# Second graph convolution: b2 is added to the rows of x on GpSimd, not by matmuls with a column of ones

### Which function is being tuned?

```python
# x is (50000, 256); src, dst are (50000,), sorted by dst
def sage_conv(x, src, tgt, W_l, b, W_r):
    agg = segment_sum(x[src], tgt) / maximum(count, 1.0)[:, None]
    return agg @ W_l + b + x @ W_r

h = relu(sage_conv(layernorm(x), src, dst, W1_l, b1, W1_r))
x = x + sage_conv(h, src, dst, W2_l, b2, W2_r)
# then a feed-forward on the 24,999 rows that a router picks, rows of layernorm(x),
# and x = x + layernorm(x) + what it adds to those rows
```

### Which lines change?

GpSimd loads b2 as a row on 125 partitions. After the gathers for group g it waits for the rows of x of group g - 2 and adds b2 to them in place, one instruction over the four tiles; it counts `xb`. VectorE waits for `xb` where it waited for the load of x. `dense` of the second convolution gets no bias, so its first product of a tile starts the accumulation. The waits for the constants count one load more, and GpSimd has such a wait too.

```diff
+        b2_row = sb("b2_row", [R, D])
...
+            gp.dma_start(b2_row[:, :], b2.rearrange("(a d) -> a d", a=1).broadcast_to([R, D])).then_inc(q["bias_ld"], 16)
...
+            pool.wait_ge(q["bias_ld"], 16 * 7)
             pool.wait_ge(q["blk_idx"], 1)
...
+            def bias_b(g, s, turn):
+                pool.wait_ge(b[f"x{s}"], 32 * (turn + 1))
+                gp.tensor_tensor(X[0:R, s], X[0:R, s], b2_row[:, None, :].broadcast_to([R, TN, D]), ALU.add).then_inc(b["xb"], 1)
+
             for g in range(4):
                 gather_h(g, g % 2, g < 2)
+                if g >= 2:
+                    bias_b(g - 2, g % 2, 0)
             with pool.Fori(2, NG // 2) as i:
                 for s in range(2):
                     gather_h(2 * i + s, s, False)
+                    bias_b(2 * i + (s - 2), s, i - 1)
+            for s in range(2):
+                bias_b(NG - 2 + s, s, NG // 2 - 1)
...
             def x1_b(g, s, turn, spread=False):
                 dve.wait_ge(b["D"], g + 1)
-                dve.wait_ge(b[f"x{s}"], 32 * (turn + 1))
+                dve.wait_ge(b["xb"], g + 1)
...
-                dense(s, 0, "w2l", "w2r", b["D"], asked)
+                dense(s, None, "w2l", "w2r", b["D"], asked)
```

More of the change, by code:

```diff
@@ L171, in gnn_ffn_kernel @@
         fa, fb = sems("fa_", fix_names), sems("fb_", fix_names)
-        b = sems("b_", "h0 h1 x0 x1 ga0 ga1 st0 st1 idx S Sw T A D hi lo x1s stats aggr sqrt rstd nmr dot prod tab base")
+        b = sems("b_", "xb h0 h1 x0 x1 ga0 ga1 st0 st1 idx S Sw T A D hi lo x1s stats aggr sqrt rstd nmr dot prod tab base")
         c = sems("c_", "step counted total cand octs over8 over rest_in stat_out max8 tab8 idx sidx g0 g1 sc0 sc1 "
@@ L638, in _ @@
             after(v.tensor_copy(stat[:, :, 0].bitcast(i32), src_i), q["rec_done"])
-            dve.wait_ge(q["bias_ld"], 16 * 6)
+            dve.wait_ge(q["bias_ld"], 16 * 7)
             dve.wait_ge(q["w1r"], 1)
```

### What did one profiled run look like?

How to read it: one execution, slowest core, us unless ns; L and a number is a source line. 1 busy time by engine, 2 the same in 40 slices (tenths; PEclk the granted TensorE clock), 3 DMA queues, 4 the chain that set the end, 5 groups by cost and what they waited for, 6 DMA issues and landing times.

```text
span 3115.8 us, 76806 instructions
## 1 busy us (share of the span) xinstructions
PE 3010.6 (97%) x23436; PEld 2905.3 (93%) x23437; DVE 2341.6 (75%) x7803; ACT 1940.2 (62%) x3933; POOL 2052.9 (66%) x2341
## 2 busy tenths in 40 slices
PE   2999999999998999999999998999999999999998
PEld 2999999999998999999999988898999999989997
DVE  7888888888875999999999987876555555555543
ACT  2988888888884666666666655444544445445443
POOL 5666666666645565656666555777777777777873
PEclk9999999999999999999999999999999999999999
DMA  5777777777766888888888873211222112222220
GB/s 136 189 194 191 194 195 194 195 194 194 192 175 176 239 238 235 241 235 241 232 240 237 238 215 89 51 42 41 48 42 46 41 40 47 43 45 51 45 50 22
DMA packets 471653, 448.14 MB, mean 144 GB/s; under 512 B 172093, under 2 KB 426780, under 8 KB 471574
## 3 DMA queue, kind: packets, MB, share of 16 engines
q1 hardware_dynamic: 341574, 259.34, 29.9%
q0 software_dynamic: 127600, 184.74, 24.8%
q10 hardware_dynamic: 2400, 3.15, 0.3%
HBM read 316.97 MB, written 130.37 MB: 144 GB/s over the span
## 4 chain that ended last, share of the span: by engine, by line
PE 76%; POOL 11%; issue 8%; DVE 2%; DMA 1%; ACT 1%; SPq 1%; POOLq 0%; DVEq 0%; ACTq 0%
PE ps L1514 15%; PE ps L1516 15%; PE ps L1515 15%; PE ps L1528 14%; PE ps L1521 6%; POOL sb_HB L422 4%; PE ps L1668 3%; PE ps L1669 3%; PE ps L1670 3%; POOL sb_SG L422 2%; POOL result L504 2%; POOL rest_rows L511 2%; PE ps L1543 2%; POOL sb_pool_scrap L386 0%; POOL sb_G L422 0%
## 5 line engine op out<-in xcount | busy, mean ns | idle before, releaser
L422 POOL DMA_INDIRECT sb_G<-hidden,sb_idx x500 | 522.8, 1046 | 215.8 <-issue 174.8
L422 POOL DMA_INDIRECT sb_G<-in_x,sb_idx x500 | 523.3, 1047 | 175.4 <-issue 175.1
L714 DVE TENSOR_TENSOR sb_U<-ps,sb_U 128x500 fp32r<-128x500 f32 x800 | 501.7, 670 | 179.9 <-ACT sb_U L1282 179.0
L1282 ACT ACTIVATE sb_U<-ps 128x500 fp32r<-128x500 f32 x800 | 436.3, 587 | 264.3 <-PE ps L1528 200.9
L1528 PE MATMUL ps<-sb_S,sb_G 128*128 128x100 f32 x4000 | 483.2, 277 | 36.2 <-ACT sb_G L1301 21.6
L1528 PEld LDWEIGHTS ps<-sb_S,sb_G 128*128 128x128 f32 x4000 | 470.6, 195 | 37.8 <-issue 20.1
L1161 DVE TENSOR_TENSOR sb_U<-sb_GL,sb_U 128x500 fp32r<-128x500 f32 x408 | 277.5, 682 | 268.6 <-ACT sb_U L1447 266.1
L1514 PE MATMUL ps<-sb_f_hi,sb_U 128*125 128x256 f32 x1632 | 464.5, 285 | 8.0 <-DVE sb_U L1161 7.7
L1515 PE MATMUL ps<-sb_f_lo,sb_U 128*125 128x256 f32 x1632 | 460.0, 282 | 0.0
L1516 PE MATMUL ps<-sb_f_hi,sb_U 128*125 128x256 f32 x1632 | 459.3, 281 | 0.0
L1446 ACT ACTIVATE sb_GL<-ps,sb_fb_col 128x500 f32<-128x500 f32 x408 | 277.4, 680 | 230.8 <-PE ps L1670 185.4
(11 more groups left out here) (303 smaller groups left out, 8719.1 us busy)
## 6 DMA issues: line engine op xcount, KB each, us to landing
sb_X<-in_x SPq DMA_DIRECT2D x200, 448.0 KB
hidden<-sb_O SPq DMA_DIRECT2D x100, 448.0 KB
sb_X<-hidden SPq DMA_DIRECT2D x100, 448.0 KB
result<-sb_O SPq DMA_DIRECT2D x100, 448.0 KB
sb_X<-in_x SPq DMA_DIRECT2D x200, 52.0 KB
sb_edge_tab<-edge_records SPq DMA_DIRECT2D x500, 2.0 KB
sb_G<-in_x,sb_idx POOLq DMA_INDIRECT x500
sb_G<-hidden,sb_idx POOLq DMA_INDIRECT x500
```

What stands on the lines that cost most here:

```text
L422: gp.indirect_dma_start(out=out_t[:, j], out_offset=None, in_=table, in_offset=bass.IndirectOffsetOnAxis(ap=offsets[:, j:j + 1], axis=0), ...
L714: v.tensor_tensor(lo[:, s, d, :], banks[bank][:, 0:GN], hi[:, s, d, :].bitcast(fp32), ALU.subtract).then_inc(e["lo"], 1)
L1282: s_.activation((XTH if own else ATH)[:, s, d, :], banks[bank][:, 0:GN], ACT.Copy).then_inc(e["hi"], 1)
```

### What were the times without the change?

| | before |
|---|---|
| median of 3 runs | 3119.7 us (3117.21 to 3120.9) |
| the profiled execution | 3117.58 us, span 3115.8 us |
| mean granted TensorE clock | 0.991 |
| PE busy | 3010.6 us, 97% |
| DVE busy | 2341.6 us, 75% |
| ACT busy | 1940.2 us, 62% |
| POOL busy | 2052.9 us, 66% |
| chain that ended last | PE 76%, POOL 11%, issue 8% |

### What happened to the run time?

The kernel now needs 6.8% more time.

| | before | after |
|---|---|---|
| median | 3118.98 us (4 runs) | 3334.55 us (4 runs, 3325.44 to 3338.54) |
| ratio | | 1.0679, 95% interval 1.0665 to 1.0693 |
| span of the profiled execution | 3115.8 us | 3323.7 us |
| mean granted TensorE clock | 0.991 | 0.966 |
| mean period of a group, cast to cast of GpSimd, over the stage | 9.27 us | 11.24 us |

The change costs 216 us. The third stage is untouched: its first copy on GpSimd starts at 1877.16 us before and at 2083.80 us after, so 207 of the 208 us of longer span are lost ahead of it.

A forecast was written before the change was run, and what follows sets the result against it. GpSimd was to bound the second convolution at 9.8 us per group: 0.57 x 93 = 53 us more, less a few us in the first and last groups, so 3119.7 + 50 = 3170 us, range 3130 to 3205.

The forecast's parts named there:

- The matmuls: Second convolution, TensorE: taking four matmuls per group off it saves 0.48 us of 9.23, or 48 us over 100 groups.
- The addition's own time: GpSimd, between two sets of gathers: adding over 125x1024 elements takes 2.3 us per group, within 1.9 to 2.7.
- The step that failed: Second convolution, GpSimd: 7.5 us of work plus 2.3 us of addition give a period of 9.8 us, 0.6 above before.
- The lateness of x: Second convolution: rows of x come late for the first additions; some 90 to 95 of 100 groups run at GpSimd's pace.
- The forecast's rival: Second convolution: addition takes 1.0 us, GpSimd under 8.75 us, TensorE remains the bound, about 3075 us; chance of faster 0.12.

### Why was the prediction wrong?

The direction was right, the size was not: 3170 us in a range of 3130 to 3205 were forecast, 3334.6 us were measured. The main cause of the excess over the forecast is a wait that the change puts into GpSimd's queue: GpSimd stands idle until x has landed, 143 us in all, and the gathers behind it stand too.

- The matmuls. Their removal was priced at 48 us. With them out and no addition in their place (b2 left out of the result) the kernel took 3079.1 us in its one execution, 42 us below the kernel before: right.
- The addition's own time. It was put at 2.3 us, estimated from iota, which only writes, at 0.82 us per 1000 elements; it takes 2.41 us in the profile after. The forecast concluded that GpSimd would set the pace at 9.8 us per group. An addition of that size on a buffer that nobody needs, which waited for nothing, gave 9.92 us per group and 3187.7 us. This is the case that the forecast described, and it lies within its range.
- The step that failed is that the period of a group was set to 7.5 us of gathers and 2.3 us of addition, 9.8 us, the work of GpSimd and nothing else. The lateness of x was named, but only for the first additions. In truth x is late all through the stage: GpSimd idled for 143.1 us until x landed, and the mean period was 11.24 us.

That wait works as follows. The addition for group g - 2 stands in GpSimd's queue between the gathers of g and of g + 1. While it waits for x, the gathers wait, although they need no x. And x comes late because SyncE issues its load behind a load of h that waits for TensorE's transposes; where GpSimd waited, x then had landed 5.4 to 9.2 us after the issue, 7.4 in the median (1418.77 to 1426.85 in one turn of the profile after). Before the change only VectorE waited for x. It came to it about 8.3 us after the issue (1309.39 to 1317.67 in one turn), and the trace shows none of its time lost there: x was in time, by the 7.4 us of the kernel after probably with little to spare, and GpSimd asks for it earlier. Now transposes, load of x, GpSimd, gathers, neighbour sums and the next transposes form a ring, and a delay anywhere in it comes round again: TensorE, which before was busy without a pause from 1160 to 1640 us, waited 133.7 us for gathered rows in the stage.

Three measurements carry this. The same addition on a buffer that nobody needs, with no wait, took 3187.7 us, 147 us less than the change. With the change whole and only the load of x issued ahead of that of h and of the store, the wait fell from 52.1 to 3.7 us in 480 us, and the kernel took 3216.4 us, 118 us less. There the addition started about 5.1 us after the issue of x, nearly always without a wait: x was issued earlier and landed sooner too, which fits with no load of h and no store ahead of it, though this was not measured apart. And the wait kept with one multiplication of one element in the addition's place took 3227.7 us, against 3079.1 us with neither: the wait costs 149 us even where GpSimd has almost nothing to add.

One pair of runs does not show the wait. With 16 multiplications of one element in the addition's place the kernel took 3261.1 us with the wait and 3252.6 us (one execution) without it. There the multiplications without the wait took 3.2 us a block instead of 2.4, since they ran beside VectorE's instructions; these 0.8 us a group are as many as the wait took in the other kernel.

The two costs about add up, which no run explains: over the 3079.1 us with neither, the addition alone costs 109 us, the wait alone 149 us, and both 255 us. The mean periods go along: 8.82 us with neither, 9.92 with the addition, 10.27 with the wait, 11.24 with both. Over 93 periods these are 102, 135 and 225 us; the rest lies at the ends of the stage.

VectorE's stalls are real but second. Its instructions with two operands in SBUF, and a tensor-scalar from SBUF, stand still while the addition runs: the instruction that builds a mask of 128x500 elements took 3.50 us instead of 0.74. Where nothing waits for x they cost little that shows: the period of 9.92 us is that of GpSimd's own work, since the stall falls on one instruction a group (1304 ns instead of 171) and VectorE still fits into the 9.9 us. With the wait they strike at changing places. A block of one-element multiplications of the addition's length behind the same wait took 3261.1 us, 73 us less than the change, and this is what may hang on what the real addition does to its surroundings; it is an estimate, as the two kernels differ in what they do and not in the stalls alone. How much of it is VectorE's delay, and how much the lower clock, was not taken apart: TensorE's granted clock was 0.91 between 1300 and 1500 us, where it kept 1.00 both before and with the addition that waits for nothing. A set of neighbour sums behind a pause of 2.23 us took 3.87 us at a granted clock of 0.59, where one without a pause took 2.45 at 1.00; this lies in the ring too.

The forecast's rival, an addition at iota's pace of 1.0 us and a kernel of 3075 us, failed at its condition: the addition takes 2.41 us.

The Trainium skill, GPSIMD Engine Reference, section 3.1, gives 4497 ns for a float32 addition of 2048 elements per partition, from which 2.25 us for 1024 is an estimate; the trace has 2.41 us and decides. For the stalls it has, in SBUF — State Buffer, "Who interferes with whom", the rule that a VectorE instruction with two SBUF inputs contends with a GpSimd instruction that reads SBUF, and that the port pair they share is "an exclusive lock". The trace agrees: the instruction of 0.74 us took 3.50, while those with one operand in PSUM kept their 1.23 to 1.26 us for two under the addition. By the profile that long instruction had started at 1413.82, 0.57 us before the addition, and it was the one to be held: the addition took its usual 2.38 us.

### What carries over to other kernels?

Work put on an engine with time to spare also brings its wait into that engine's queue: ask when its operand lands against the time at which the queue reaches it, in the new rhythm, and what stands behind it in order. Here the addition's own time cost 109 us, and the wait for a load that nobody had needed so early 147 us more. Before giving up such a move, look at the order in which the loads are issued: one load moved ahead of two other transfers on SyncE was worth 118 us, though even then the change lost against 3120 us, since the addition takes 2.4 us and the queue had 1.7.

### What did the runs show of the hardware that was not expected?

- The exclusion works both ways. In the kernel with 16 multiplications of one element and no wait, GpSimd's multiplication takes 182 ns at the least and up to 702 ns, and a block of 16 takes 3.08 instead of 2.4 us while VectorE's mask keeps its 0.73 us. In the kernel after, the cast behind the addition took 0.66 us instead of 0.19 while the held mask was still running.
- In the kernel whose addition waits for nothing, a tensor-scalar of VectorE on 125x4 elements, with one operand in SBUF, is held under GpSimd's addition (1304 ns in the mean instead of 171); a reciprocal on as many elements right ahead of it, also under the addition, is not (169 ns in both).
